# First expert layer of a macaron block: rows gathered by a slot table instead of scattered

## The chip, the cores and the metric

The kernel runs on one NeuronCore of a Trainium2 chip. The metric is the device time of one execution in microseconds (us), median of three runs. Engines are named as in the profile: PE is TensorE (PEld its weight loads), DVE VectorE, ACT ScalarE, POOL GpSimd, SP SyncE, which only issues DMAs here. L603 is line 603 of the kernel before, unless "after" stands with it.

## What is computed

The input is 8 batches of 512 tokens with 128 features (4096 tokens, 32 tiles of 128). Layer norm, experts, layer norm, attention, layer norm, experts again, each with a residual:

```
x = x + 0.5 * ffn(layernorm(x), gate_w, w1, w2)
x = x + attention(layernorm(x), Wq, Wk, Wv, Wo, head_scales, head_dirs)
x = x + 0.5 * ffn(layernorm(x), gate_w, w1, w2)

# ffn: 16 experts, 128 -> 512 -> 128, capacity 320, top 1
logits = tokens @ gate_w.T
top1 = argmax(logits); mask = one_hot(top1)
ranks = cumsum(mask, axis=0) - 1            # place of a token in its expert
mask = mask * (ranks < capacity)            # a token past the capacity is dropped
out = softmax(logits)[top1] * (gelu(row @ w1[e]) @ w2[e])     # 0 where dropped
```

A token's slot is 320 * expert + rank, one of 5120. The attention is causal with a window of 128, 4 sink keys and 8 heads of 16.

## The kernel before

All engines run hand-written programs that meet by semaphores. There are four stages.

**Routing.** Per batch of 4 tiles: `means` on DVE (L1060 statistics, L1063, L1065), `rstds` on POOL (L1331, a power), the shift on DVE (L1069), the normalised rows on ACT (L869), their transposes on PE (L552), a copy on ACT (L881), the logits on PE (L560), the one-hot choice on DVE (`r_route`, L1081 to L1095), the ranks on PE (L567, L569: a triangle of ones times the one-hots) and the slot numbers on DVE (`r_place`, L1101 to L1118). Then POOL scatters each token's row of 132 values (the raw x, mean, rstd, weight, token number) with one indirect DMA per tile (L1337) into the table `slots` in DRAM, which SP has filled with empty rows before.

**Experts, phase 0.** Eight pairs of experts, each of 640 slots in 5 columns of 128. SP loads a pair's rows (L480, L491) and, once, copies x in DRAM to `x1` (L483). DVE normalises the rows (`norm`, L1144, five instructions) to `en`; PE transposes (`turn_in`, L592), DVE copies (L1151, L1152); PE multiplies by w1 (`up`, L603) and w2 (`down`, L613) with ACT's gelu between (L913); PE turns back (`turn_back`, L627) and DVE adds weight times result to x (`add_back`, L1162, five). POOL scatters these rows by token number to `x1` (L1358). In PE's step for pair p the order is up(p,0), down(p-1,1), up(p,1), turn_in(p+1), down(p,0), turn_back(p-1).

**Attention.** SP waits for the last scatter and reloads x from `x1` (L520). Each engine then runs `step(b)` for b from -3 to 9, four tiles t in a step; while tile k = 4b + t is worked on, batch b+3 is normalised (statistics `astats`), batch b+2 projected and rotated (`rope` on POOL, `rotate` on DVE for the second half of batch 0, L436 to L439), bent (`bend`, DVE, L1219 to L1225), batch b+1 stacked into bf16 parts (`stack`, L1234 to L1244, in two halves), and the batches before are routed for the second expert layer. `maxima` (L1189) is DVE's largest part. The order on an engine is that in which step is written. The same routing code serves this stage, with its own scatters of 4 rows per batch.

**Experts, phase 1**, with scatters into the output, ends the kernel.

PE also runs `warm(n)` at the start of a stage: n multiplications of 128x512 whose result nobody reads (L541).

## Time and profile before

| | us |
|---|---|
| median of 3 runs (604.33 to 606.33) | 604.76 |
| the profiled execution | 605.69 |
| its span, first to last instruction | 603.7 |
| PE busy | 478.9 (79%) |
| DVE busy | 349.1 (58%) |
| ACT busy | 314.9 (52%) |
| POOL busy | 221.5 (37%) |
| chain that ended last: PE, DVE, issue | 47%, 24%, 10% |

The span is one execution; its own time is 2 us longer. In the chain, "issue" is time in which an engine waited for nothing that the profile shows. The trace names tiles without buffer numbers, so both expert layers and both routings share their lines.

### The profile page before, as it was taken

How to read it: one execution, taken by the hardware profiler on the slowest of the kernel's cores; microseconds unless marked ns; L12 is line 12 of the kernel's file. 1: busy time of each engine (PE TensorE's matmuls, PEld its weight loads, DVE VectorE, ACT ScalarE, POOL GpSimd, SP SyncE). 2: the span in 40 equal slices, each digit the busy share in tenths (PEclk: the TensorE clock that was granted, in tenths of full speed). 3: DMA queues.
4: the chain of work that ended last, by engine and by line, in shares of the span. 5: the costliest groups of instructions: out<-in, count | busy, mean ns of one | idle time of the engine just before them, and what ended most of it. 6: DMA issues, size and time to landing. Idle time of an engine off the chain costs nothing.

```text
span 603.7 us, 11660 instructions
## 1 busy us (share of the span) xinstructions
PE 478.9 (79%) x3083; PEld 315.5 (52%) x3083; DVE 349.1 (58%) x1826; ACT 314.9 (52%) x624; POOL 221.5 (37%) x265
## 2 busy tenths in 40 slices
PE   3555499999284889899898898999999936999980
PEld 2443167777133556565465555655665523777750
DVE  2676124433159777879879798888867342343320
ACT  3435054444144476776767768677676532444430
POOL 1677303545535050502325323252030341154462
PEclk9999999999786799989999999999899957999995
DMA  7811445554236000000000000000000012555520
GB/s 250 240 45 46 170 135 168 172 173 153 85 87 216 0 3 1 19 1 19 2 18 17 18 8 10 20 19 20 18 20 19 17 36 75 148 171 155 172 75 14
DMA packets 44831, 45.81 MB, mean 76 GB/s; under 512 B 4935, under 2 KB 34016, under 8 KB 44760
## 3 DMA queue, kind: packets, MB, share of 16 engines
q1 hardware_dynamic: 40184, 37.13, 20.2%
q0 software_dynamic: 4608, 8.22, 3.9%
q8 instruction: 17, 0.28, 0.2%
q14 instruction: 22, 0.18, 0.1%
HBM read 29.61 MB, written 19.17 MB: 81 GB/s over the span
## 4 chain that ended last, share of the span: by engine, by line
PE 47%; DVE 24%; issue 10%; DMA 6%; ACT 5%; POOL 4%; SPq 1%; DVEq 0%; POOLq 0%; ACTq 0%
PE b L613 11%; PE sc L603 11%; DVE junk L1189 9%; PE b L772 3%; PE sc L711 3%; POOL slots L1337 2%; PE b L683 2%; DMA rows<-slots 2%; ACT qT L1007 2%; DMA slots<-pay,slot_i 2%; PE b L592 2%; PE sc L737 2%; PE b L627 2%; PE b L552 1%; PE b L780 1%
## 5 line engine op out<-in xcount | busy, mean ns | idle before, releaser
L1189 DVE CUSTOM_DVE_ANT_0 junk<-sc,cht 128x256 bf16<-128x256 f32 (+1 forms) x256 | 82.1, 386 | 11.1 <-PE sc L711 9.9
L913 ACT ACTIVATE hT<-sc 128x320 f32<-128x320 f32 x128 | 56.0, 437 | 41.3 <-PE sc L603 30.3
L1337 POOL DMA_INDIRECT slots<-pay,slot_i x64 | 63.4, 990 | 36.9 <-issue 18.9
L603 PE MATMUL sc<-enT,w1s 128*128 128x320 f32 x256 | 74.0, 433 | 0.8 <-DVE enT L1152 0.4
L1383 POOL COPY vaug<-vall 128x64 f32<-128x64 f32 (+1 forms) x32 | 7.9, 250 | 181.6 <-PE b L780 108.1
L613 PE MATMUL b<-hT,w2s 128*128 128x320 f32 x256 | 73.9, 433 | 0.0
L772 PE MATMUL b<-probs,vaug 128*32 128x256 f32 x448 | 60.9, 386 | 0.0
L977 ACT ACTIVATE probs<-sc 128x1024 f32<-128x1024 f32 x48 | 49.1, 1023 | 20.7 <-PE sc L740 20.7
L1358 POOL DMA_INDIRECT x<-yrow,ytok x40 | 38.9, 972 | 56.5 <-DVE yrow L1162 46.8
L1144 DVE TENSOR_SCALAR en<-rows 128x128 f32<-128x128 f32 (+1 forms) x80 | 22.7, 372 | 63.8 <-DMA rows<-slots 63.5
L1358 POOL DMA_INDIRECT out<-yrow,ytok x40 | 38.9, 972 | 54.2 <-DVE yrow L1162 44.5
L603 PEld LDWEIGHTS sc<-enT,w1s 128*128 128x128 f32 x256 | 47.5, 190 | 19.8 <-issue 1.7
L613 PEld LDWEIGHTS b<-hT,w2s 128*128 128x128 f32 x256 | 47.4, 190 | 17.7
L920 ACT COPY yT<-b 128x320 f32<-128x320 f32 x32 | 13.6, 425 | 73.2 <-PE b L613 38.8
L737 PE MATMUL sc<-cht 128*128 128x512 bf16 (+1 forms) x128 | 45.8, 364 | 4.6 <-DVE mx L1189 3.8
L740 PE MATMUL sc<-qT,kT 108*128 108x256 bf16 x224 | 45.5, 276 | 0.0
L1162 DVE SCALAR_TENSOR_TENSOR yrow<-b,rows 128x128 f32<-128x128 f32 x80 | 22.3, 344 | 39.4 <-PE b L627 39.2
L969 ACT COPY qT<-b 96x1024 bf16<-96x1024 bf16 x32 | 32.2, 1007 | 18.8 <-PE b L691 18.8
L869 ACT ACTIVATE xn<-xall,nbias,rstd 128x128 f32<-128x128 f32 (+1 forms) x64 | 27.1, 485 | 27.0 <-DVE nbias L1069 27.0
L541 PE MATMUL sc<-cht 128*128 128x512 bf16 x42 | 15.2, 515 | 30.5 <-DMA slots<-pay,slot_i 18.5
L552 PE MATMUL b<-cft,xn 128*128 128x128 f32 x64 | 18.5, 388 | 21.7 <-ACT xn L869 21.7
L711 PE MATMUL sc<-kT,qT 96*128 96x256 bf16 (+1 forms) x256 | 32.5, 274 | 1.2 <-ACT kT L990 0.7
(142 smaller groups left out, 953.9 us busy)
## 6 DMA issues: line engine op xcount, KB each, us to landing
w1s<-in_L_ffn_w SPq DMA_DIRECT2D x32, 256.0 KB, 3.0
w2s<-in_L_ffn_w SPq DMA_DIRECT2D x32, 256.0 KB, 2.9
slots<-fresh SPq DMA_DIRECT2D x16, 330.0 KB, 4.5
rows<-slots SPq DMA_DIRECT2D x16, 330.0 KB, 3.4
xall<-in_L_attn_x SPq DMA_DIRECT2D x8, 256.0 KB, 4.0
xall<-x SPq DMA_DIRECT2D x8, 256.0 KB, 2.8
out<-xall SPq DMA_DIRECT2D x8, 256.0 KB, 2.3
slots<-pay,slot_i POOLq DMA_INDIRECT x64, 2.3
```

The costliest lines, as they stand in the source:

```text
L603: mm(hid[f], w1s[a][:, P * f:P * (f + 1)], enT[:, :, HALF * a:HALF * (a + 1)], start=True, stop=True).then_inc(e_hid, 1)
L613: last = mm(yps[a], w2s[a][:, f, :], hT[a][:, f, :], start=(f == 0), stop=(f == FC - 1))
L711: last = mm(bank[:, g, lo:2 * P], qT[0:KR, j, g, t, :], kT[0:KR, j, t - 1:t + 1, :] if t else kT[0:KR, j, t, :], start=(g == 0), stop=(g = ...
L737: mm(bank[:, lo:], identb, tab16["turned_window"].rearrange("p (b q) -> p b q", b=2)[:, lo:].unsqueeze(2).to_broadcast([P, 2 - lo, G, P]), ...
L740: last = mm(bank[:, kb], kT[:, j, t - 1 + kb, :], qT[:, j, :, t, :], start=False, stop=(kb == 1), skip_group_check=True)
L772: last = mm(b5[2 * HD * j:2 * HD * (j + 1), 0:G * P], vaug[:, t - 1 + kb, j, :], probs[t % 2][:, j, kb].rearrange("p g q -> p (g q)"), sta ...
L913: nc.scalar.activation(hT[a][:, f, :], hid[f], ACT.Gelu_apprx_tanh).then_inc(e_gelu, 1)
L969: nc.scalar.copy(qT[0:KR, :, :, td, :].rearrange("r k g q -> r (k g) q"), b4h[0:KR, :].rearrange("r (h q) -> r h q", h=H)).then_inc(q_copi ...
L977: nc.scalar.activation(probs[t % 2][:, 2 * h:2 * h + 2].rearrange("p j b g q -> p j (b g q)"), sc[h][:], ACT.Exp).then_inc(st_exp, 1)
L1189: ins = v.tensor_tensor_reduce(junk[:, H // 2 * h + i, lo:], sc[h][:, i // G, 2 * P * (i % G) + lo:2 * P * (i % G + 1)], tab16["window"][: ...
L1337: gp.indirect_dma_start(out=slots_d[phase], out_offset=bass.IndirectOffsetOnAxis(ap=slot_i[s][:, t:t + 1], axis=0), in_=pay[s][:, t, :], i ...
L1358: gp.indirect_dma_start(out=to, out_offset=bass.IndirectOffsetOnAxis(ap=ytok[u][:, c:c + 1], axis=0), in_=yrow[u][:, c, :], in_offset=None ...
```

## The change

Only the first routing, the first expert phase and the way its results reach x change; the arithmetic of attention and of the second expert phase stays.

**Routing in 4 groups of 8 tiles** (`d_` functions), all of x kept in SBUF, statistics, choice and slots over 8 tiles at once. The normalised rows `xn0` are stored to DRAM (`xn_rows`) by SP, four DMAs. No payload rows and no scatters. Instead each token's slot is split into lane (slot mod 128) and block (slot div 128, of 40). For each tile an instruction on POOL builds `lanes0` (128 x 128: the token number where the column is the token's lane, else 0; the last group's second half on DVE), one on DVE builds for 8 tiles `blocks0` (1 where the column is the token's block), and PE adds up lanes0 transposed times blocks0 over all 32 tiles in one bank of PSUM: the result, 128 lanes by 40 blocks, holds for each slot the token that fills it (`source`; 0 for an empty slot, whose result nobody reads).

**Experts, phase 0.** POOL gathers 128 normalised rows per indirect DMA by `source`, 40 in all, and waits before each pair but the first for the gathers of the one before. DVE's `norm` is one copy of 128x640; `put_back` copies the results from PSUM over the rows, unweighted, and SP stores them whole per pair to `y_rows`. A pair's 640 columns are now contiguous per expert. PE's warm-up is of 30 instead of 8.

**Attention.** No copy to x1, no reload. Per batch DVE writes the four slot columns as integers (`point_y`, first in its step at t = 0), POOL gathers four tiles from `y_rows` (`gather_y`, t = 0) and DVE adds weight times row to x (`add_y`, t = 1, four instructions) ahead of that batch's statistics. There is one buffer of indices and one of gathered rows. The empty slot rows for the second layer are written early, and the loop of `step` runs over b = 3, 4 instead of 2, 3, 4, the rest written out.

```diff
 # POOL, after the routing
+            for g in range(NG):
+                if g + 2 < NG:
+                    d_rstds(g + 2)
+                d_lanes_all(g)
+            pool.wait_ge(xn_out, 16 * NG)
+            pool.wait_ge(d_source, 1)
+            for a in range(PAIRS):
+                wait(pool, gathered, 16 * PC * a)
+                for c in range(PC):
+                    gp.indirect_dma_start(out=rows[:, a, c, 0:D], out_offset=None, in_=xn_d,
+                                          in_offset=bass.IndirectOffsetOnAxis(ap=source[:, PC * a + c:PC * a + c + 1], axis=0),
...
+            pool.wait_ge(y_out, 16 * PAIRS)
+            def gather_y(bb):
+                wait_apart(pool, y_idx, bb + 1)
+                for t in range(TB):
+                    gp.indirect_dma_start(out=ygot[:, t, :], out_offset=None, in_=y_d,
+                                          in_offset=bass.IndirectOffsetOnAxis(ap=yidx[:, t:t + 1], axis=0),
...
+                    if t == 0 and has(b + 3, B):
+                        gather_y(b + 3)
 # PE, routing
+            def d_place(g):
+                pe.wait_ge(d_blocks, g + 1)
+                for t in range(RG):
...
+                    last = mm(b7[:, 0:HI], lanes0[g % 2][:, t, :], blocks0[g % 2][:, t, :], start=(g == 0 and t == 0), stop=(g == NG - 1 and t == RG - 1), skip_group_check=True)
+            for g in range(NG):
+                if g + 1 < NG:
+                    d_turn(g + 1)
+                d_ranks(g)
+                if g + 1 < NG:
+                    d_logit(g + 1)
+                d_place(g)
 # DVE
+            for g in range(NG):
+                if g + 2 < NG:
+                    d_means(g + 2)
+                d_choose(g)
+                if g + 2 < NG:
+                    d_shift_of(g + 2)
+                d_slots(g)
+            dve.wait_ge(d_table, NG)
+            v.tensor_copy(source[:, :], b7[:, 0:HI]).then_inc(d_source, 1)
...
+                    if phase == 0:
+                        v.tensor_copy(en[:], rows[:, bass.ds(p, 1), :, 0:D].rearrange("p a c d -> p (a c) d")).then_inc(e_xn, PC)
+                        return
+                def put_back(p):
...
+                    v.tensor_copy(r[:, 0:4], b4[:, :].rearrange("p (c d) -> p c d", c=4)).then_inc(e_rows, 4)
+                    v.tensor_copy(r[:, 4], b5[:, 0:P]).then_inc(e_rows, 1)
...
+                    if t == 0 and has(b + 3, B):
+                        point_y(b + 3)
...
                     if t == 1:
                         if has(b + 3, B):
-                            dve.wait_ge(x1_in, (b + 4) * 16)
-
-                            wait(dve, a_xn, (b + 3) * TB)
+                            add_y(b + 3)
+                            wait_apart(dve, a_xn, (b + 3) * TB)
                             means((b + 3) * TB, astats, amv, aveps, a_var)
+            def add_y(bb):
+                dve.wait_ge(y_in, (bb + 1) * (16 * TB))
+                for t in range(TB):
...
+                    ins = v.scalar_tensor_tensor(xf, ygot[:, t, :], weight0[:, bass.ds(n, 1)], xf, ALU.mult, ALU.add)
 # SP
-            for b in range(B):
-
-                wait(sp, x1_in, 16 * b)
-                sp.dma_start(xall[:, TB * b:TB * (b + 1), :], x1_b[b]).then_inc(x1_in, 16)
+                def y_store(p):
+                    sp.wait_ge(e_rows, (p + 1) * PC)
+                    sp.dma_start(y_p[bass.ds(p, 1)].rearrange("a p c d -> p a c d"), rows[:, bass.ds(p, 1), :, 0:D]).then_inc(y_out, 16)
```

Two places show how instructions move. POOL at the start of the attention, from the last DMA of phase 0 to the rotation of batch 1's first half; before:

```order
L1358 DMA x<-yrow,ytok 4096x128 x10
L1331 TENSOR_TENSOR arstd<-aveps,cft 128x4 x2
L436 TENSOR_TENSOR roped<-qkv,cft 128x384
L437 TENSOR_TENSOR rtmp<-qkv,cft 128x24x8
L438 TENSOR_TENSOR rtmp<-qkv,cft 128x24x8
L439 TENSOR_TENSOR roped<-roped,rtmp 128x384
L1331 TENSOR_TENSOR arstd<-aveps,cft 128x4
L436 TENSOR_TENSOR roped<-qkv,cft 128x384
```

And after:

```order
L1553 DMA rows<-xn_rows,source 128x128 x40
L1562 DMA ygot<-y_rows,yidx 128x128 x4
L1520 TENSOR_TENSOR arstd<-aveps,cft 128x4
L1562 DMA ygot<-y_rows,yidx 128x128 x4
L1520 TENSOR_TENSOR arstd<-aveps,cft 128x4
L493 TENSOR_TENSOR roped<-qkv,cft 128x384
L494 TENSOR_TENSOR rtmp<-qkv,cft 128x24x8
L495 TENSOR_TENSOR rtmp<-qkv,cft 128x24x8
L496 TENSOR_TENSOR roped<-roped,rtmp 128x384
L1562 DMA ygot<-y_rows,yidx 128x128 x4
L1520 TENSOR_TENSOR arstd<-aveps,cft 128x4
L493 TENSOR_TENSOR roped<-qkv,cft 128x384
```

The gathers for batches 1 and 2 stand between batch 0's and batch 1's power and rotation.

DVE in the same stretch, from the end of batch 0's `bend` over the first half of its `stack` to batch 2's statistics; before:

```order
L1225 TENSOR_TENSOR rest<-roped,part 128x768
L1234 CAST part<-rest 128x768
L1238 TENSOR_TENSOR qs<-rest,part 128x16x16
L1239 TENSOR_TENSOR ks<-rest,part 128x8x16
...
L1060 BN_STATS astats<-xall 128x6 x4
L1063 BN_AGGR amv<-astats 128x2 x4
```

And after:

```order
L1400 TENSOR_TENSOR rest<-roped,part 128x768
L1490 CAST yidx<-slot 128x4
L1409 CAST part<-rest 128x768
L1413 TENSOR_TENSOR qs<-rest,part 128x16x16
L1414 TENSOR_TENSOR ks<-rest,part 128x8x16
...
L1498 SCALAR_TENSOR_TENSOR xall<-ygot,weight,xall 128x128 x4
L1161 BN_STATS astats<-xall 128x6 x4
L1164 BN_AGGR amv<-astats 128x2 x4
```

The indices of batch 2 are written only after batch 0 is bent, and the second half of batch 0's stack and its `maxima` follow behind the sum that needs these rows.

## Rows read from the trace of the kernel before

**Rows 1.** Windows: us, busy us of PE, PEld, DVE, ACT, POOL, then PEclk, DMA, GB/s

```profile
20.00:50.00 30.00, 16.86 (x81) 13.07 (x80) 19.43 (x138) 12.92 (x32) 23.53 (x24) 1.00 0.34 104
255.00:480.00 225.00, 205.32 (x1716) 129.09 (x1712) 175.52 (x981) 159.44 (x293) 65.53 (x90) 0.98 0.05 15
```

**Rows 2.** Chain that ended last, start of the experts: start us, us, what

```profile
68.48 3.67 DMA rows<-slots
72.16 7.55 DMA rows<-slots
80.14 1.36 PE b L592 x5
```

**Rows 3.** The chain, `down` of two pairs in a row

```profile
90.67 2.15 PE b L613 x8
...
100.38 2.16 PE b L613 x8
```

**Rows 4.** Timeline, first batch of the routing: start us, us, instruction

```profile
6.25 0.87 DVE L1060 BATCH_NORM_STATS2 stats<-xall 128x6 f32<-128x128 f32 x4
...
7.90 1.04 POOL L1331 TENSOR_TENSOR rstd<-veps,cft 128x4 f32<-128x4 f32 x1 [6.86 <-DVE veps L1065]
...
9.17 1.65 ACT L869 ACTIVATE xn<-xall,nbias,rstd 128x128 f32<-128x128 f32 x4 [2.69 <-DVE nbias L1069]
...
12.02 1.89 PE L560 MATMUL b<-gwT,xnT 128*128 128x16 f32 x8 [0.68 <-ACT xnT L881]
```

**Rows 5.** Groups by line and shape: busy us, mean ns of one

```profile
L438 POOL TENSOR_TENSOR rtmp<-qkv,cft 128x192 f32<-128x192 f32 x15 | 8.8, 586 | 0.0
...
L1383 POOL COPY vaug<-vall 128x64 f32<-128x64 f32 x20 | 5.0, 255 | 111.4 <-PE b L780 61.9 <-PE b L772 49.5
```

**Rows 6.** Timeline, a batch's logits on PE within the attention

```profile
271.31 1.06 PE L560 MATMUL b<-gwT,xnT 128*128 128x16 f32 x8 [0.22 <-DVE psd L1212]
```

**Rows 7.** The chain, end of the first experts and PE's warm-up

```profile
154.57 1.39 DVE yrow L1162 x5
...
160.30 0.97 POOL x L1358
...
161.57 2.15 DMA x<-yrow,ytok
...
166.56 3.57 PE sc L541 x8
```

**Rows 8.** Timeline, start of the attention, DVE and POOL

```profile
166.52 0.87 DVE L1060 BATCH_NORM_STATS2 astats<-xall 128x6 f32<-128x128 f32 x4 [10.01 <-DMA xall<-x]
...
169.17 0.16 DVE L1069 SCALAR_TENSOR_TENSOR anbias<-amv,arstd 128x4 f32<-128x4 f32 x1 [1.16 <-POOL arstd L1331]
...
174.03 1.00 POOL L436 TENSOR_TENSOR roped<-qkv,cft 128x384 f32<-128x384 f32 x1 [0.34 <-ACT vall L949]
...
178.51 0.26 DVE L1219 TENSOR_TENSOR dprod<-roped,dirs 128x96 f32<-128x96 f32 x1
...
181.48 0.56 DVE L1234 CAST part<-rest 128x768 bf16<-128x768 f32 x1
...
188.39 0.28 DVE L1189 CUSTOM_DVE_ANT_0 junk<-sc,cht 128x128 bf16<-128x128 f32 x1
```

**Rows 9.** Windows, DVE alone: us, busy us, PEclk, DMA, GB/s

```profile
178.50:192.00 13.50, 12.98 (x59) 0.73 0.71 246
281.00:300.00 19.00, 17.56 (x100) 1.00 0.06 15
```

**Rows 10.** Timeline, tile t = 0 and 1 of a batch in the attention

```profile
274.67 0.24 POOL L1383 COPY vaug<-vall 128x64 f32 x1 [9.29 <-PE b L780]
...
281.51 0.87 DVE L1060 BATCH_NORM_STATS2 astats<-xall 128x6 f32 x4
```

**Rows 11.** DMA issues: count, KB each, median us to landing

```profile
rows<-slots SPq DMA_DIRECT2D x16, 330.0 KB, 3.4
```

**Rows 12.** Scatters in the attention: ns min/median/max, first and last start us

```profile
L1337 POOL DMA_INDIRECT slots<-pay,slot_i x24: 966/973/1083, 303.2 to 475.7; - x24
```

413 lines of the change are left out of this document (280 added, 133 removed).

## The prediction

> **What bounds the kernel now.** I read the windows first, then the chain of waits through the three places that the change touches, then the timeline at each of them.
>
> In the routing PE is busy 16.9 of 30 us and POOL 23.5 [rows 1]. The first experts start late: the last scatter has landed at 68.48, pair 0's rows take 3.67 and pair 1's 7.55, and PE's transposes of pair 1, which stand ahead of down(0,0), begin at 80.14 [rows 2]. From there PE sets the pace: a pair takes 100.38 - 90.67 = 9.71 us [rows 3]. After the last turn_back come five products on DVE, the scatters, one each 1.27 us (160.30, 161.57), a landing of 2.15 [rows 7] and the reload; batch 0's statistics start at 166.52 [rows 8]. In the attention PE is the busier engine (205 of 225 us, DVE 176) [rows 1], but two stretches belong to DVE: 178.5 to 192, with 12.98 of 13.5 us busy, and in each batch one like 281 to 300, 17.56 of 19 [rows 9]. What is put there into DVE's order is paid.
>
> **1. Routing.** Removed are 32 scatters and the wait for their landing; added are, per group of 8, one-hot lanes on POOL, blocks on DVE and 8 products on PE. First group: before, the first logits ended at 12.02 + 1.89 = 13.9 [rows 4]. With 8 tiles instead of 4 the statistics add 1.3 us (0.87 and their aggregation), the power up to 1.0 (1.04 for 4 columns; whether it grows isn't shown), ACT's rows 1.65, the logits 1.89 [rows 4]; ACT's copy and 0.36 MB more ahead of the last table in the queue are some 1.3, an estimate: 13.9 + 7.1 = 21.0, with choice and transposes between the first ranks at about 22.
> A round on PE is then ranks 0.9, a wait for DVE's slots and the lanes, 8 place products, 8 transposes. DVE's nine linked operations from ranks to lane cost 2.3 (0.16 for a few columns, 0.28 for 128 [rows 8], and the links). A lane instruction is 128 columns of one input on POOL: below it lies the copy of 64 columns at 255 ns, above it two inputs of 192 at 586 [rows 5]; I take 0.45, so half a group is 1.8. A place product has the stationary operand of the logits and 40 moving columns for 16, and both are loads of 128x128: 8 tiles cost 2 x 1.89 = 3.8 at the routing's rate [rows 4], 2 x 1.06 = 2.1 at the attention's [rows 6]; transposes 2.2 and 1.1. A round is thus 0.9 + 2.3 + 1.8 + 3.8 + 2.2 = 11.0, or, when PE is fast, about 7.8, where DVE's 7.7 of statistics, choice and slots is the floor. Three rounds and a last one without transposes, with the first ranks at 22, give 22 + 33 + 8.8 = 63.8 in the one case, and 22 + 23.4 + 6.7 = 52 in the other. PE's work in a round is denser than now, so I take two slow rounds and then fast ones: 22 + 22 + 7.8 + 6.7 = 58.5 for the finished table.
> The rates are the clock's two levels by their effect: the trace grants 1.00 in both stretches [rows 1], yet one pass takes 236 ns in the routing and 132 in the attention [rows 4, 6].
> The Trainium skill (TensorE: Matmul & The Clock Gate, Part 1: The HAM clock gate) says that the array starts at half clock and that sustained activity releases it. By that rule alone the table would be there at 52, not 58.5; it is a rival below.
>
> **2. Start of the experts.** Five gathers at 1.27 us and a landing: 4 x 1.27 + 2.3 = 7.4. The landing of a gather isn't shown: it lies between the scatter's 2.15 [rows 7] and the 3.4 of a load of five times the size [rows 11]; being a transfer of the scatter's size, I take 2.3. Pair 1 waits for pair 0, so it is there at 58.5 + 2 x 7.4 = 73.3, DVE's copy makes it 73.9: against 80.14 that is **-6.2**. The 30 warm-up products take 3.57 / 8 = 0.45 each at the slow rate [rows 7]; if only the first 8 are slow, they end about with pair 0's gathers; slow throughout (13.4 us) they would put pair 1 near 79, 5 us later. Later pairs need 7.4 of 9.71, so they are hidden; without that cover each us above 9.71 would cost 6 us. DVE's shorter copies, the contiguous columns and the 8 stores lie beside PE: nothing. The stores of xn_rows and of the empty rows (12 DMAs) run beside rounds 3 and 4.
>
> **3. Hand-over.** Before, 154.57 to 166.52 = 11.95. Now two copies 1.0 (bounded by the five products' 1.39 [rows 7]), SP's store of 330 KB 3.4 [rows 11], four gathers 3 x 1.27 + 2.3 = 6.1, 0.1 between: 10.6. **-1.3**.
>
> **4. The start of the attention**, counted from batch 0's rows. Before: batch 0's maxima at 188.39 - 166.52 = 21.9 [rows 8]. Now, one after the other: add_y 1.2 (four products at 1.39 / 5 = 0.28, and a wait for the last), statistics, power and shift 2.8 (166.52 to 169.17 + 0.16 [rows 8]; 1.5 of it before the power): 4.0. Then the index copy 0.2 and batch 1's gathers 6.2: 10.4. add_y and statistics of batch 1: 13.1. POOL's power of batch 1 stands **ahead** of batch 0's rotation, which before began at 174.03, and now begins at 14.2 and takes its half 3.3 (1.0 + 2 x 0.586 + 1.0 [rows 5, 8]): 17.5. bend 181.48 - 178.51 = 3.0 [rows 8]: 20.5. Only now may batch 2's indices be written: 0.2 and 6.2 of gathers: 26.9, with the first half of the stack beside them. add_y, statistics: 29.6. From 181.48 to 188.39 lie 6.9 us, 1.5 of statistics, 5.4 of stack and shift; the second half and the shift are about 3.2 of these: 32.8. That is 32.8 - 21.9 = **+10.9**. All of it is DVE's order, and what is late next is bend of batch 1 (behind POOL's rotation, behind the same gathers) and so every later tile; PE and ACT wait.
>
> **5. Five more batches.** For batches 3 to 7 the gathers start behind the copy of 274.67 + 0.24 and land at 274.95 + 3.8 + 2.3 = 281.1, just ahead of 281.51, where the statistics start now [rows 10]: hidden, with 0.4 us to spare. The four sums, 1.2, lie in DVE's stretch: 5 x 1.2 = **+6.0**. point_y falls into DVE's wait at t = 0. Below, 5 x 0.6 = 3 if half is found again in waits; above, 5 x 1.6 if the gathers come 0.4 late.
> Here a rule speaks against the change. The trace shows POOL's 24 scatters in the attention, with DVE's casts and copies of fp32 going on, at 966 to 1083 ns, median 973 [rows 12]. The Trainium skill (SBUF — State Buffer, SBUF: two separate sides) says that while DVE copies fp32 within SBUF in its fast mode, POOL cannot write its descriptors. By that rule each gather that meets a cast or copy would be longer by up to the copy's own time, some 0.6 a batch as an estimate, and the five batches would cost 9 instead of 6; the row shows hardly any such lengthening.
>
> **Sum:** -6.2 - 1.3 + 10.9 + 6.0 = +9.4. Against the profiled execution that is 605.69 + 9.4 = 615.1; the median of the runs lies 0.9 below it, so 604.76 + 9.4 = **614.2**. The second experts keep their own path and cost nothing new.
>
> **The rivals.**
> - *PE goes fast early*: the table at 52 instead of 58.5, -6.5: 607.7. For it, the denser products; against it, the 236 ns that hold through the whole routing now. Chance 0.17.
> - *Lanes or gathers are dear*: a POOL tensor operation with two scalars at 0.7 instead of 0.45 lengthens each round by 1 to 2 us, and gathers that land after 3.3 add 1 us at four waits: +7, 621. Only bounds speak on either. Chance 0.15.
> - *Gathers set the experts' pace*: a pair's five would have to take 10.7 instead of 7.4; then 6 pairs add 1 us each: 620. The scatters' spacing is against it. Chance 0.04.
> - *Faster than before*: PE, 205 of 225 busy, sets the attention's pace, and DVE's later start at batch 0 is taken up in the waits of DVE for PE between batches 0 and 2; place, the first two batches; price, 4 instead of 10.9, and 2 instead of 6 in the later ones. Sum -1.5, 603; together with an early clock 597. It decides if maxima of batch 0, though late, isn't what PE waits for. Against it, 12.98 of 13.5 us busy on DVE up to exactly that point. Chance 0.10.
> - *The forecast*, 609 to 619: chance 0.54.
>
> **How the numbers follow.** A measurement of this kernel can tell 0.3%, 1.8 us, from no change. Faster takes most of the fourth rival: 0.08. Same, its rest and the low end of the first, 0.07. Slower 0.85. The range: low end, the table at 52, the start of the attention at 9, later batches at 3: -12.7 - 1.3 + 9 + 3 = -2, 602.8; high end, the table at 64 (-0.8), 12 for the start with slower gathers, 8 for the batches: -0.8 - 1.3 + 12 + 8 = +18, 622.7. I take 603 to 623, which leaves out most of the fourth rival and the tails.
>
> **What would show it.** The profile after should have `source` written by DVE near 58 (52 to 64); lane instructions at about 0.45 us; the transposes of pair 1 near 74 and pairs 9.7 apart; gathers 1.27 apart; between batch 0's statistics and its maxima some 33 us from the landing of its rows, with two waits of DVE for gathers, 6 us each from the index copy; and batches some 1.2 us longer than now. The forecast is wrong if DVE doesn't wait for batches 1 and 2, if the batches keep their length, or if the table comes after 64.

## The result, and the profile after

The changed kernel takes **635.88 us** (median of 10 runs, 632.72 to 639.2) against 606.3 for the kernel before in the same session (10 runs, 602.34 to 610.4): ratio **1.0484**, 95% interval 1.0447 to 1.0521. That is 29.6 us slower where 9.4 were forecast and 18 were the end of the range. The direction is right, the size is wrong by a factor of three. The profiled execution is at 637.86 us with a span of 636.1, so the two profiled spans are 32.4 us apart, and what follows accounts for that difference.

The page first: busy time by engine, and the chain that ended last by engine.

```profile
PE 502.8 (79%) x3165; PEld 334.4 (53%) x3165; DVE 347.1 (55%) x1716; ACT 309.4 (49%) x609; POOL 246.5 (39%) x289
...
PE 34%; DVE 23%; issue 16%; POOL 13%; DMA 8%; ACT 4%; POOLq 0%; SPq 0%; DVEq 0%; ACTq 0%
```

In the kernel before, PE held 47% of that chain and POOL 4%. POOL has become a part of the path, with its lanes and its gathers.

**Where the time went.** One place per stage, found in both traces, gives the bookkeeping. DVE's product `vsink` occurs once a batch, so its starts are a clock of the attention.

| place | before | after | behind by | this stage | forecast |
|---|---|---|---|---|---|
| transposes of pair 1 | 80.14 | 90.06 | +9.9 | +9.9 | -6.2 |
| results of the last pair leave PSUM | 154.57 | 165.40 | +10.8 | +0.9 | 0 |
| batch 0's rows are there | 166.52 | 176.47 | +10.0 | -0.9 | -1.3 |
| maxima of batch 0 | 188.39 | 211.46 | +23.1 | +13.1 | +10.9 |
| `vsink` of batch 0 | 204.65 | 228.04 | +23.4 | +0.3 | 0 |
| `vsink` of batch 5 | 388.45 | 422.43 | +34.0 | +10.6 | +6.0 |
| `vsink` of batch 7 | 455.68 | 488.56 | +32.9 | -1.1 | 0 |

The last column adds up to the forecast's +9.4; the first row alone is 16 us off.

**The routing.** Timeline of one round, group 1, on DVE, POOL and PE:

```profile
37.68 0.17 DVE L1264 CAST lane<-whole 128x8 f32<-128x8 int32 x1
...
37.96 6.58 POOL L502 TENSOR_SCALAR lanes<-cft,lane 128x128 f32<-128x128 f32 x8 [5.07 <-DVE lane L1264]
...
41.57 1.90 PE L666 MATMUL b<-blocks,lanes 128*128 128x40 f32 x8 [2.58 <-POOL lanes L502]
44.59 1.93 PE L666 MATMUL b<-blocks,lanes 128*128 128x40 f32 x8 [1.11 <-POOL lanes L502]
...
48.17 0.69 PE L654 MATMUL b<-onehot,cht 128*128 128x128 bf16 x8
...
48.99 0.29 DVE L1254 TENSOR_TENSOR place<-b,base 128x128 f32<-128x128 f32 x1 [8.29 <-PE b L654]
```

Eight lanes take POOL 6.58 us, and PE waits for POOL ahead of both halves of `place`. Behind the lanes come the second half (1.9), transposes, ranks and DVE's 2.35 of slots: 51.34 - 37.96 = 13.4 us for this round. The ranks of the four groups begin at 21.52, 34.77, 48.06 and 59.69 us: two rounds of 13.3, then one of 11.6, which has no transposes, since those of a group stand ahead of the ranks of the group before it and the last group has none behind it. `source` is written at 70.28 (58.5 was forecast). What a lane costs on the two engines shows in the view of the tile:

```profile
L502 POOL TENSOR_SCALAR lanes<-cft,lane x28: 783/792/1140, 24.7 to 65.7; 128x128 f32<-128x128 f32 x28
L502 DVE TENSOR_SCALAR lanes<-cft,lane x4: 340/368/406, 63.5 to 64.3; 128x128 f32<-128x128 f32 x4
```

**The experts.** Pair 0's first gather is issued at 71.50, pair 1's at 80.92, when pair 0's last has landed: 9.4 us a pair where 7.4 were forecast. This is the timeline there:

```profile
71.50 1.28 POOL L1553 DMA_INDIRECT rows<-xn_rows,source  x1 [5.01 <-issue]
...
80.27 0.82 DVE L1306 COPY en<-rows 128x640 f32<-128x640 f32 x1 [7.71 <-DMA rows<-xn_rows,source]
80.92 1.00 POOL L1553 DMA_INDIRECT rows<-xn_rows,source  x1 [2.91 <-DMA rows<-xn_rows,source]
```

**The start of the attention**, DVE and POOL, from the sum of batch 0 to its maxima; it answers to [rows 8]:

```profile
176.47 1.14 DVE L1498 SCALAR_TENSOR_TENSOR xall<-ygot,weight,xall 128x128 f32<-128x128 f32 x4 [9.48 <-DMA ygot<-y_rows,yidx]
...
181.35 1.07 POOL L1562 DMA_INDIRECT ygot<-y_rows,yidx  x1 [1.08 <-DVE yidx L1490]
...
187.87 1.14 DVE L1498 SCALAR_TENSOR_TENSOR xall<-ygot,weight,xall 128x128 f32<-128x128 f32 x4 [7.33 <-DMA ygot<-y_rows,yidx]
...
199.79 1.14 POOL L1562 DMA_INDIRECT ygot<-y_rows,yidx  x1 [4.67 <-DVE yidx L1490]
...
206.43 1.14 DVE L1498 SCALAR_TENSOR_TENSOR xall<-ygot,weight,xall 128x128 f32<-128x128 f32 x4 [5.07 <-DMA ygot<-y_rows,yidx]
...
211.46 0.28 DVE L1364 CUSTOM_DVE_ANT_0 junk<-sc,cht 128x128 bf16<-128x128 f32 x1
```

The two waits of DVE for gathers are there, 7.3 and 5.1 us, and so is POOL's wait of 4.7 us for an index copy that stands behind `bend`. From landing to maxima: 35.0 us.

**The later batches.** Windows from `vsink` to `vsink`, batches 1 to 4, of the kernel before:

```profile
239.40:276.30 36.90, 33.89 (x275) 21.98 (x275) 29.90 (x161) 26.22 (x49) 9.31 (x14) 0.95 0.03 8
276.30:313.90 37.60, 33.13 (x280) 20.85 (x279) 31.51 (x171) 26.82 (x51) 13.51 (x18) 1.00 0.05 15
313.90:351.40 37.50, 33.30 (x280) 20.77 (x280) 31.68 (x171) 26.82 (x51) 13.48 (x18) 1.00 0.05 14
351.40:388.40 37.00, 33.28 (x280) 20.81 (x281) 31.63 (x171) 26.80 (x51) 13.50 (x18) 1.00 0.05 15
```

and of the changed one:

```profile
263.20:301.90 38.70, 34.12 (x276) 21.08 (x276) 31.54 (x165) 26.17 (x49) 13.75 (x19) 0.96 0.05 15
301.90:342.40 40.50, 35.32 (x280) 22.04 (x281) 32.69 (x176) 26.90 (x51) 17.51 (x23) 0.92 0.07 21
342.40:382.70 40.30, 34.39 (x280) 21.60 (x281) 33.13 (x177) 26.77 (x51) 17.43 (x23) 0.96 0.07 21
382.70:422.40 39.70, 34.53 (x280) 21.30 (x279) 32.83 (x175) 26.72 (x51) 16.82 (x22) 0.96 0.07 20
```

DVE has 1.2 to 1.6 us more to do, as forecast, but a batch is 1.8 to 2.9 longer, PE is busy up to 2.2 us longer with the same products, and the mean granted clock of TensorE (the column behind POOL's), before 1.00 in three of the four, is 0.92 to 0.96 in all. The timeline of one such batch, DVE, POOL and PE around the sums:

```profile
269.38 1.14 DVE L1498 SCALAR_TENSOR_TENSOR xall<-ygot,weight,xall 128x128 f32<-128x128 f32 x4 [0.80 <-DMA ygot<-y_rows,yidx]
...
273.27 0.98 POOL L493 TENSOR_TENSOR roped<-qkv,cft 128x384 f32<-128x384 f32 x1
273.32 1.00 DVE L1418 COPY ks<-part 128x192 bf16<-128x192 bf16 x1
...
274.77 0.28 DVE L1425 TENSOR_TENSOR xall<-b,xall 128x128 f32<-128x128 f32 x1
...
275.10 0.35 PE L820 MATMUL b<-kT,qT 96*128 96x4 bf16 x8 [2.39 <-DVE xall L1425]
```

A window of 3 us behind it:

```profile
276.00:279.00 3.00, 2.80 (x11) 1.22 (x12) 2.90 (x18) 1.22 (x2) 2.92 (x5) 0.50 0.29 87
```

DVE waits 0.8 us for rows, sums for 1.1, does the statistics and a half of the stack, and only then frees the bank for which PE has been waiting for 2.39 us. One copy of that stack takes 1.00 us beside POOL's product of 128x384, where the same copy takes 0.20 alone, and the next one 0.61 instead of 0.18: 1.2 us of the 2.39. In the three later batches PE waits 2.93, 2.64 and 2.54 us, with such a copy in each. Behind the pause the granted clock is 0.50, the level of 1.2 GHz, and the array is back at 2.4 GHz 3.4 us later (6.8 us in the second of the batches). The wait, the sums, the held copy and a stretch of PE at half rate are thus all there. What each is worth isn't shown by this trace: a stretch of 3.4 us at half rate also lies in the first window of the kernel before (0.95), whose batch isn't long for it.

### The profile page after: what moved, and what is told of

The parts are those of the page before. It is cut to its first block, busy times and chain, and to the rows that moved or that the text cites. A ratio compares the mean times of both kernels' runs of the same rounds, so it can differ in the third digit from the quotient of the medians.

```text
span 636.1 us, 11265 instructions
## 1 busy us (share of the span) xinstructions
PE 502.8 (79%) x3165; PEld 334.4 (53%) x3165; DVE 347.1 (55%) x1716; ACT 309.4 (49%) x609; POOL 246.5 (39%) x289
## 4 chain that ended last, share of the span: by engine, by line
PE 34%; DVE 23%; issue 16%; POOL 13%; DMA 8%; ACT 4%; POOLq 0%; SPq 0%; DVEq 0%; ACTq 0%
DVE junk L1364 7%; PE b L710 7%; PE sc L700 6%; DMA rows<-xn_rows,source 4%; PE b L869 4%; POOL lanes L502 4%; POOL rows L1553 3%; DMA ygot<-y_rows,yidx 3%; POOL ygot L1562 2%; PE sc L834 2%; PE sc L837 2%; PE sc L808 1%; PE b L622 1%; ACT qT L1108 1%; PE b L877 1%
## 5 line engine op out<-in xcount | busy, mean ns | idle before, releaser
L869 PE MATMUL b<-probs,vaug 128*32 128x256 f32 x448 | 62.3, 393 | 0.0
L1553 POOL DMA_INDIRECT rows<-xn_rows,source x40 | 40.2, 1005 | 38.2 <-DMA rows<-xn_rows,source 20.4
L1562 POOL DMA_INDIRECT ygot<-y_rows,yidx x32 | 33.2, 1039 | 43.9 <-DMA y_rows<-rows 25.0
L837 PE MATMUL sc<-qT,kT 108*128 108x256 bf16 x224 | 46.8, 283 | 0.0
L1526 POOL DMA_INDIRECT slots<-pay,slot_i x32 | 31.9, 996 | 24.7 <-DVE slot_i L1219 13.9
L603 PE MATMUL sc<-cht 128*128 128x512 bf16 x64 | 23.2, 527 | 20.0 <-DMA ygot<-y_rows,yidx 11.3
L1108 ACT COPY qT<-b 12x1024 bf16<-12x1024 bf16 x32 | 32.2, 1005 | 1.9 <-PE b L844 1.1
L869 PEld LDWEIGHTS b<-probs,vaug 128*32 128x32 f32 x448 | 20.9, 111 | 21.4 <-issue 8.6
L966 ACT ACTIVATE xn<-xall,nbias,rstd 128x128 f32<-128x128 f32 (+1 forms) x64 | 26.7, 485 | 10.1 <-DVE nbias L1170 5.7
```

Source lines behind the costliest of these rows:

```text
L837: last = mm(bank[:, kb], kT[:, j, t - 1 + kb, :], qT[:, j, :, t, :], start=False, stop=(kb == 1), skip_group_check=True)
L869: last = mm(b5[2 * HD * j:2 * HD * (j + 1), 0:G * P], vaug[:, t - 1 + kb, j, :], probs[t % 2][:, j, kb].rearrange("p g q -> p (g q)"), sta ...
L1108: nc.scalar.copy(qT[KR:KR + MR, :, :, tc, :].rearrange("r k g q -> r g k q"), b6h[KR:KR + MR, 0:G * P].rearrange("r (g q) -> r g q", g=G). ...
L1553: gp.indirect_dma_start(out=rows[:, a, c, 0:D], out_offset=None, in_=xn_d, in_offset=bass.IndirectOffsetOnAxis(ap=source[:, PC * a + c:PC ...
L1562: gp.indirect_dma_start(out=ygot[:, t, :], out_offset=None, in_=y_d, in_offset=bass.IndirectOffsetOnAxis(ap=yidx[:, t:t + 1], axis=0), bou ...
```

## The experiments

Each ratio is to the kernel before, run in the same session; the changed kernel stands at 1.0484.

**1. Lanes shared by two engines** (e1_lanes_split).

```diff
 # PE, place
-                        if g == NG - 1 and t:
-                            pe.wait_ge(d_lanes_v, 1)
-                        else:
-                            pe.wait_ge(d_lanes, 2 * g + t // 4 + 1)
+                        pe.wait_ge(d_lanes if t else d_lanes_v, g + 1)
 # DVE, every group
+                d_lanes_of(v, g, 0, d_lanes_v)
 # POOL, every group
-                d_lanes_of(gp, g, 0, d_lanes)
-                if g < NG - 1:
-                    d_lanes_of(gp, g, 1, d_lanes)
+                d_lanes_of(gp, g, 1, d_lanes)
```

> Edit: of each group's eight one-hot lanes DVE builds the first four (0.29 us each by its own four of the last group) and POOL the last four, side by side, instead of POOL all eight one after the other (6.6 us). Theory A (the table came late because eight lanes at 0.82 us stand in each round): the two halves of place are ready 2.3 and 3.4 us after the slots, a round is then 0.9 + 3.6 (logits) + 3.8 (place) + 1.9 (transposes) = 10.2 to 11.3 instead of 13.3, the table stands at 62 to 64 instead of 70.3, and the kernel is 6 to 8 us shorter, 628 to 630. Rival B (PE at its slow rate sets the round, and the lanes lie beside its work): the round stays within 0.5 us of 13.3, the kernel within 2 us of its 636. Rival C (DVE's new 1.2 us per group delays its choice of the next group): the round shrinks by under 1 us.

Measured: 626.28 us, ratio 1.0345 (1.0295 to 1.0396), some 8 us less. The timeline of a round:

```profile
45.05 3.53 POOL L502 TENSOR_SCALAR lanes<-cft,lane 128x128 f32<-128x128 f32 x4 [6.79 <-DVE lane L1261]
45.60 1.17 DVE L502 TENSOR_SCALAR lanes<-cft,lane 128x128 f32<-128x128 f32 x4
...
46.91 3.66 PE L663 MATMUL b<-blocks,lanes 128*128 128x40 f32 x16 [0.90 <-DVE lanes L502]
```

`place` now runs through in one piece, a round takes 10.3 to 10.5 us (`place` at 26.14, 36.59, 46.91), and `source` is there at 59.2 instead of 70.3. Theory A holds, and its gain was even under-estimated: 11 us of the table's lateness were the order and the engine of the lanes. PE's passes are as slow as before (3.57 us for the 16 of the logits), though PE is now busy 23.0 of the 24.9 us from 26.0 to 50.9. So the round is now PE's own work at that rate.

The attention's order is as in the changed kernel, so its batches are a second look at the later ones above. No copy is held there, and PE waits only 1.0 to 1.7 us for the addition, yet three of the four batches have a stretch at 1.2 GHz behind it (3.4, 6.8 and 3.4 us). The fourth has none and still takes 38.7 us, against 37.0 in the kernel before:

```profile
372.60:411.30 38.70, 33.30 (x280) 20.81 (x280) 32.55 (x175) 26.83 (x51) 16.98 (x22) 1.00 0.07 20
```

**2. Two pairs of gathers in flight** (e2_two_in_flight).

```diff
-                wait(pool, gathered, 16 * PC * a)
+                wait(pool, gathered[a % 2], 16 * PC * (a // 2))
 # DVE, norm
-                        dve.wait_ge(gathered, (p + 1) * (16 * PC))
+                        dve.wait_ge(gathered[(u + 1) % 2], (j + u + 1) * (16 * PC))
```

> Edit: the row gathers of an experts' pair wait for the pair two back instead of the pair just before, so two pairs are in flight. Theory (a pair's five gathers, 5.2 us of issues and a landing of over 3, take 9.3 to 10 us one after the other, which lies at or over PE's 9.71, and pair 1 waits for the whole of it): pair 1's rows are there 6.5 us after pair 0's instead of 9.3, the transposes of pair 1 begin at 87 instead of 90, later pairs run ahead of PE at 6.5 to 7 us each, PE's pair is 9.6 to 9.7 us, and the kernel is 3.5 to 5 us shorter. Rival (PE's own work sets the pace from pair 1 on): only pair 1 comes earlier if at all, pairs 9.7 to 10 apart as now, 0 to 2 us shorter. Rival (descriptors of two pairs collide in the queue and landings grow from 3.2 to over 5): no gain, or slower.

The copies of pair 0 and pair 1 start at 79.83 and 85.76, 5.9 us apart instead of 8.9; the landings have not grown (2.5/3.2/4.2 us, least, median and most, against 2.5/3.2/4.3), and later pairs are ahead of PE. From `source` to batch 0's rows it is 101.8 us instead of 106.2: the theory holds in the trace, with -4.4. The runs themselves don't tell it from the changed kernel: 632.59 us, ratio 1.0472 (1.0426 to 1.0518), though the profiled span is 629.5. One batch of its attention, the third of the four, is of use below: it waits 0.9 us for rows, has the sums, PE waits 1.5 us for the addition, and it is 39.8 us long (37.5 in the kernel before) with the clock at 1.00 all through:

```profile
336.42:376.18 39.76, 33.32 (x280) 20.81 (x280) 32.87 (x176) 26.85 (x51) 17.59 (x23) 1.00 0.07 21
```

**3. PE kept busy in the routing** (e6_filled_routing).

```diff
+            def fill(g, n):
+                for _ in range(n):
+                    mm(sc[g % 2][:, 1, :], identb, cht[:, 0:512], start=True, stop=True)
...
             def d_place(g):
+                fill(g, 8)
                 pe.wait_ge(d_blocks, g + 1)
```

> Edit: products of no use fill PE's idle time in the routing, 8 of 512 columns ahead of the first transposes, 8 ahead of each group's first half of place and 4 ahead of its second. Theory (the two fast rounds that the forecast counted on did not come because PE idled between its pieces; with PE busy it goes to the fast rate): one pass of place and logits takes 0.12 us instead of 0.24, a round is 6.6 (lanes) + 1.0 + 1.0 + 0.5 + 2.3 = 11.4 instead of 13.3, the table stands at about 63, and the kernel is 5 to 7 us shorter. Rival A (the rate stays, whatever PE is given): the fillers only get in the way, the table up to 3 us later, the kernel 0 to 4 us longer. Against the lanes' theory it says nothing: their 6.6 us stay in either case.

Measured: 633.45 us, ratio 1.0488 (1.0439 to 1.0537), no difference. PE did go to the fast rate in the first and third group and in half of the second, and fell back in between. Timeline, `place`:

```profile
28.74 1.05 PE L673 MATMUL b<-blocks,lanes 128*128 128x40 f32 x8
...
42.55 1.93 PE L673 MATMUL b<-blocks,lanes 128*128 128x40 f32 x8 [1.08 <-POOL lanes L502]
...
55.89 1.08 PE L673 MATMUL b<-blocks,lanes 128*128 128x40 f32 x8 [0.93 <-POOL lanes L502]
```

From lanes to lanes the rounds take 11.3, 13.5 and 10.5 us instead of 13.3, 13.4 and 11.6. So a round at the fast rate is 1 to 2 us shorter, as expected (11.4), and the 6.6 us of the eight lanes stay in it. But `source` comes at 68.7 instead of 70.3: of the 3.2 us won until then, the last group gave 1.6 back, since its fillers stood in the way of its second half. The "5 to 7 us" of the expectation are wrong because the fast rate came for parts of the routing only, and because of this last group.

**4. The sums left out** (e5_no_sums), for batches 3 to 7.

```diff
                 dve.wait_ge(y_in, (bb + 1) * (16 * TB))
+                if not isinstance(bb, int) or bb > 2:
+                    return
```

> Left out: the weighted sums of the first expert layer for batches 3 to 7 (four products a batch on DVE); the wait for the gathered rows stays, and all gathers are still issued. Theory (a batch of the steady attention is 2.75 us longer than before, of which the sums are 1.2 and the rest the wait for gathers that land late): the batches shorten by 1.2 to 1.4, the kernel by 6 to 7 us, and DVE still waits about 1 us a batch for the gathers. Rival (the wait takes the place of the sums, since both end in the same statistics): under 3 us in all. Rival (POOL's gathers, which stand ahead of its power and rotation, are what lengthens the batch): under 2 us, DVE's later waits for POOL grow.

Measured: 634.65 us, ratio 1.049 (1.044 to 1.0541), no gain, against an expected 6 to 7 us. But the windows, batches 1 to 3, say something else than "hidden":

```profile
262.70:299.60 36.90, 32.74 (x275) 20.67 (x276) 30.20 (x161) 26.31 (x49) 13.83 (x19) 1.00 0.05 15
299.60:337.60 38.00, 33.06 (x281) 20.88 (x281) 31.46 (x173) 26.86 (x51) 17.55 (x23) 1.00 0.08 22
337.60:383.20 45.60, 37.92 (x280) 23.47 (x279) 31.70 (x173) 27.17 (x53) 18.50 (x24) 0.88 0.07 20
```

The first two batches are 1.8 and 2.5 us shorter than with the sums, more than the 1.2 of the sums themselves, and within 0.4 us of the kernel before. The clock stays at 1.00, no copy is held, and PE waits at most 0.9 us for the addition. The third gives everything back. In it DVE stands still for 2.9 us ahead of `yidx` and 1.6 us within the maxima, with nothing in the profile that it waits for, PE pauses 3.6 us, and the clock is low for 17 us. No other trace has this, and what it is stays open. So this run shows what two batches cost, and is no measure of the whole.

**5. Own places for the gathered rows, indices written once** (e3_own_buffers), and, in **e4_gathers_ahead**, the gathers of batches 1 and 2 also moved ahead of the rotation. The rows go to `xn0`, which nobody needs any more.

```diff
-            link(v.memset(ygot[:], 0.0))
+            v.tensor_copy(yidx[:, :], slot0[:, :]).then_inc(y_idx, 1)
...
+                    if t == 0 and isinstance(b, int) and b == -3:
+                        gather_y(0)
+                        gather_y(1)
...
                         rstds(b + 3, aveps, arstd, a_var, a_rstd)
+                        if isinstance(b, int) and b == -3:
+                            gather_y(2)
```

The last two hunks are e4_gathers_ahead alone. In both kernels the gathers of batches 3 to 7 stand in steps 0 to 2, at t = 0 and t = 2.

> Edit: the indices of all 32 tiles are written once in the routing and each batch's gathered rows have a place of their own (the rows of xn, no longer needed by then), so no gather waits for an index copy; POOL's order at the start of the attention is unchanged. Theory (each of the two waits for an index copy, 1.1 and 4.7 us of POOL's idle time, stands in the chain to the maxima of batch 0): gather(1) starts 1 us and gather(2) 5 to 6 us earlier, batch 0's maxima come 29 to 30 us after the landing of batch 0's rows instead of 35.0, the kernel is 5 to 7 us shorter. Rival (the chain is the landing of rows and the statistics alone): under 2 us at that point.

> Edit: as e3_own_buffers, and the gathers of batches 1 and 2 are also moved ahead in POOL's order: batch 1's right behind batch 0's, batch 2's behind the power of batch 0, all ahead of the rotation. Theory (4 and 8 us of gathers stand one after the other with the statistics, since each batch's gathers wait for the batch before): the rows of batch 1 are there at 182.5 instead of 187.9 and those of batch 2 at about 187.5, so that DVE waits for neither; the maxima of batch 0 come 24 to 26 us after the landing of batch 0's rows instead of 35.0, near the 21.9 of before plus the 1.2 us sums; in the later batches DVE's wait of 0.8 to 1.1 us for gathered rows is gone and with it a fall of the granted clock; the kernel is 12 to 16 us shorter, about 620. Rival (POOL is what is late: its gathers now delay the power and the rotation by as much): 3 to 6 us shorter, and DVE waits for POOL where it waited for the gathers. Rival (PE takes over the pace from batch 0 on): the maxima earlier by 10 us, the end by under 5.

From the landing of batch 0's rows to its maxima: 206.27 - 176.40 = 29.9 us in e3_own_buffers, and 202.22 - 176.49 = **25.7** in e4_gathers_ahead, against 35.0 and before 21.9. For this stretch both expectations hold. The order on POOL in e4_gathers_ahead, timeline:

```profile
178.94 1.00 POOL L1562 DMA_INDIRECT xn<-y_rows,yidx  x1 [0.30 <-issue]
179.96 1.05 POOL L1517 TENSOR_TENSOR arstd<-aveps,cft 128x4 f32<-128x4 f32 x1
...
181.59 1.14 DVE L1495 SCALAR_TENSOR_TENSOR xall<-xn,weight,xall 128x128 f32<-128x128 f32 x4 [0.38 <-DMA xn<-y_rows,yidx]
...
187.34 2.05 DVE L1170 SCALAR_TENSOR_TENSOR anbias<-amv,arstd 128x4 f32<-128x4 f32 x1 [2.85 <-POOL arstd L1517]
```

DVE hardly waits for rows any more (0.38 us), but 2.85 us for the power, which stands behind gathers: the rival was right in part. The kernel gains only 7 us of the 12 to 16 (626.89, ratio 1.0367, 1.0327 to 1.0406; e3_own_buffers 630.27 in its one run). One batch took back 5 to 6 us: 252.94 to 295.84 is 42.9 us, and e3_own_buffers has one of 43.3.

**6. All together, with fillers** (e8_all_filled), **and with the sums spread** (e9_sums_spread).

The diff is e9_sums_spread's against e8_all_filled. It makes two changes: where the sums stand on DVE, and where the gathers of batches 3 to 7 stand on POOL.

```diff
+                    if t == 0 and has(b + 3, B) and not (isinstance(b, int) and b + 3 < 5):
+                        link(sum_y(b + 3, 3), wait_apart)
+                    if t and has(b + 4, B) and not (isinstance(b, int) and b + 4 < 5):
...
+                        sum_y(b + 4, t - 1)
                     if has(f, TILES):
                         add(f)
...
 # POOL
-                    if t == 0 and isinstance(b, int) and b == 0:
+                    if t == 2 and isinstance(b, int) and b == -1:
                         gather_y(3)
-                    if t == 0 and isinstance(b, int) and b in (1, 2):
-                        gather_y(3 + 2 * b)
-                    if t == 2 and isinstance(b, int) and b in (0, 1):
-                        gather_y(4 + 2 * b)
+                    if t == 0 and isinstance(b, int) and b == 0:
+                        gather_y(4)
+                    if t == 2 and isinstance(b, int) and b in (0, 1, 2):
+                        gather_y(5 + b)
```

> Edits together: lanes split between DVE and POOL, two pairs of row gathers in flight, the gathers of the attention ahead with places of their own, and products of no use in PE's waits of the routing (12 ahead of the first transposes, 4 or 8 ahead of place). Theory (four separate causes, each a stage of its own): -9 of the lanes, -3.5 of the two in flight, -14 of the gathers ahead; and the fillers, worth 1 us where POOL's lanes set the round, are worth 4 to 7 with lanes split, since PE's own 10.2 us then are the round: the table at 52 to 56 instead of 59.2. Sum: 635.9 - 9 - 3.5 - 14 - 5 = 604, which is the time of the kernel before. Rival (gains overlap, or the later batches' sums keep their clock falls): 610 to 616.

> Edit: as e8_all_filled, and from batch 5 on the four sums of a batch no longer stand together ahead of its statistics but one by one ahead of the addition of each tile, where DVE waits for PE. Theory (the sums cost because they lie in the one stretch of a batch where PE waits for DVE; elsewhere DVE has idle time): 1.2 us and a fall of the clock less in each of three batches, 3 to 6 us shorter than e8_all_filled, about 599 to 601, faster than the kernel before. Rival (DVE's time is paid wherever it lies): within 1 us of e8_all_filled.

Measured: 614.45 us, ratio 1.0134 (1.0091 to 1.0177), and 613.02, ratio 1.0131 (1.0097 to 1.0165). So 21 us of the 29 are explained, and the table gains nothing from fillers here either (58.8 against 59.2). Between the two kernels there is no difference, against the theory, but the pair doesn't test the sums alone, since the gathers moved too. Both have long batches again: 43.1 us (e8_all_filled), 42.8 and 42.1 (e9_sums_spread). Timeline of e9_sums_spread in the first of these:

```profile
261.36 1.00 POOL L1574 DMA_INDIRECT xn<-y_rows,yidx  x1 [0.31 <-issue]
262.38 1.05 POOL L1531 TENSOR_TENSOR rstd<-veps,cft 128x4 f32<-128x4 f32 x1
263.47 0.16 DVE L1173 SCALAR_TENSOR_TENSOR nbias<-mv,rstd 128x4 f32<-128x4 f32 x1 [3.07 <-POOL rstd L1531]
...
265.15 0.30 PE L894 MATMUL b<-cft,on 128*128 128x128 f32 x1 [3.49 <-ACT kT L1094]
```

The power of the second routing stands on POOL behind four gathers (the code at t = 2), DVE waits 3.07 us for it, ACT's copy comes late through DVE, PE pauses 3.49, and the clock is low for 6.8 us. That power runs from step 1 on. e3_own_buffers, e4_gathers_ahead and e8_all_filled have one group of gathers just ahead of one, a wait of DVE of 3.1 us there and one long batch; e9_sums_spread has two groups, waits of 3.1 and 2.7 us, and two long batches. That second long batch may hide what the spread sums gain.

**7. Gathers where nobody waits for POOL** (e10_placed), **and the same with the sums together** (e11_placed_together).

```diff
-                            gather_y(2)
+                            gather_y(2, (0, 1, 2))
...
-                    if t == 2 and isinstance(b, int) and b == -1:
-                        gather_y(3)
-                    if t == 0 and isinstance(b, int) and b == 0:
-                        gather_y(4)
-                    if t == 2 and isinstance(b, int) and b in (0, 1, 2):
-                        gather_y(5 + b)
+                        if isinstance(b, int) and b == -2:
+                            gather_y(2, (3,))
+                            gather_y(3)
+                    if t == 0 and (not isinstance(b, int) or b in (0, 1, 2, 3)):
+                        gather_y(b + 4 if isinstance(b, int) else 7)
```

> Edit: as e9_sums_spread, but in POOL's order no batch of gathers stands ahead of a power that DVE waits for. The three gathers that stood at t = 2, ahead of the power of the second routing, go to t = 0 behind the copy of vaug; of batch 2's four gathers one goes behind the rotation of batch 0, and batch 3's follow it there, where POOL had 9 us of nothing to do. Theory (in e4, e8 and e9 the batches with gathers at t = 2 last 42 to 43 us, the others 36 to 38, because DVE waits 3 us for the power behind the gathers, PE 3.5 us for DVE, and the granted clock then falls for 7 to 10 us): no batch of more than 38.5 us, two batches 5 to 6 us shorter each, the kernel at 601 to 604, level with or just ahead of the kernel before. Rival (the long batches come from PE's pauses elsewhere): one or two batches over 41 us stay, 610 to 613.

> Edit: as e10_placed, but the four sums of every batch stand together ahead of its statistics, as in the changed kernel. Theory (the sums' own price is 1.2 us a batch where PE waits for DVE; the other 1.5 us of a batch's 2.75 are the wait for late gathers and the fall of the clock behind it, both gone here): three batches 1.0 to 1.5 us longer than in e10_placed, the kernel 3 to 4.5 us longer. Rival (each sum standing together still brings a fall of the clock): 2.5 to 3 us a batch, 8 us. Rival (they are hidden): no difference.

e10_placed: **602.6 us, ratio 0.9954 (0.9931 to 0.9977)**. No batch is over 37.4 us: the theory holds, and the gain over e9_sums_spread is 10 us. e11_placed_together: 604.03, ratio 0.998 (0.9957 to 1.0004). Its windows, batches 1 to 4:

```profile
241.00:277.80 36.80, 32.77 (x277) 20.66 (x277) 30.93 (x165) 26.22 (x49) 13.55 (x19) 1.00 0.05 16
277.80:314.80 37.00, 33.00 (x281) 20.83 (x280) 32.40 (x176) 26.82 (x51) 17.57 (x23) 1.00 0.08 23
314.80:351.90 37.10, 32.94 (x280) 20.76 (x279) 32.54 (x175) 26.75 (x51) 16.57 (x22) 1.00 0.07 22
351.90:388.90 37.00, 33.06 (x282) 20.89 (x282) 32.36 (x176) 26.88 (x51) 13.44 (x18) 1.00 0.05 16
```

DVE has 31 to 32.5 us of work, within 0.7 us of the changed kernel, with the sums ahead of the statistics, yet the batches are no longer than before the change. The rows are there in time, no power is late, and the clock stays at 1.00. How PE's waits for DVE's addition (`xall`) compare between 240 and 390 us, from the view of waits (us in total, times, longest), in the changed kernel:

```profile
PE b L820 <- DVE xall L1425: 8.0, 3, 2.9
```

in e5_no_sums, which keeps the waits for rows but not the sums:

```profile
PE b L820 <- DVE xall L1425: 1.1, 2, 0.9
```

and in e11_placed_together, which keeps the sums but not the waits:

```profile
PE b L823 <- DVE xall L1427: 1.4, 1, 1.4
```

The kernel before has no such wait there. Taking either away leaves waits of 1.4 us at most at this place, with no low clock behind them (the low clock in the third batch of e5_no_sums stands behind a wait elsewhere). That is no proof that the clock makes the difference: PE's waits in e1_lanes_split and e2_two_in_flight are hardly longer (1.0 to 1.7), and there the batches are long both with and without a fall of the clock. Spreading the sums is worth 1.4 us by the medians, and the intervals of the two ratios overlap, where 3 to 4.5 were expected.

**8. Without the fillers** (e12_no_fillers).

> Edit: as e10_placed, without the products of no use in the routing. Theory (with lanes split, PE's own work at the slow rate is the round, and the fillers bought at most parts of rounds at the fast rate: the table stood at 59.4 with them and at 59.2 in e1_lanes_split without): the table at 59 to 60.5, the kernel within 1.5 us of e10_placed. Rival (the fillers carry a fast clock into the first experts): pair 0 and 1 are later by 2 us or more and the kernel 2 to 4 us longer.

**601.41 us, ratio 0.9936 (0.9912 to 0.9961)**, `source` at 59.5. Its profiled span is 600.6; batch 0's maxima begin at 188.06, as in the kernel before (188.39), and one batch has 3.4 us at 1.2 GHz. The fillers are worth nothing; this simpler kernel beats both the changed one, by 33 us (1.0484 against 0.9936 of some 605), and the one before, by 0.4 to 0.9%.

## Why the prediction was wrong, step by step

**Step 1, the table at 58.5: wrong by 11.8 us (70.3), and the largest miss.** Two errors, and a smaller one. The round was built with "half a group" of lanes at 0.45 us, 1.8 in all, and then eight tiles of `place` at PE's pace. In truth the second half of `place` waits for the eighth lane, and a lane is 0.82 us from one to the next, so that a term of 1.8 + 3.8 is 6.6 + 1.9, 2.9 us more. A round with transposes takes 13.3 instead of 11.0. In the last group POOL's four lanes take 3.5 us instead of 1.8, and it takes 10.6 in all instead of 8.8. The third round takes 11.6 instead of 11.0: the sum gave it 2.2 us of transposes that it doesn't have, which hid most of its lanes. With the first ranks 0.5 us earlier than the forecast's 22, that makes 6.5 us more than the all-slow case of 63.8.
The other error is the clock, the 5.3 us between 58.5 and 63.8: "two slow rounds and then fast ones" rested on the place products making PE's work denser, and no round was fast. Why not stays open. PE paused 2.6 and 1.1 us in each of the first three, but that alone isn't the reason: in e1_lanes_split it paused at most 0.9 us, was busy 23.0 of 24.9 us, and stayed at the slow rate all the same.
The rule of the Trainium skill that was weighed there (TensorE: Matmul & The Clock Gate, The HAM clock gate) is not borne out by e1_lanes_split; in e6_filled_routing, with fillers, the fast rate did come in two of the four groups. The estimate of 52 by that rule was also too low for its lanes: the fast rounds of e6_filled_routing took 11.3 and 10.5 us, where at most 7.8 were reckoned.

**Step 2, pair 1 two gathers of 7.4 us behind the table: wrong by 4.4.** From the first issue to the fifth it is 5.5 us (5.1 forecast), the fifth lands 3.2 later where 2.3 was taken from the scatters, POOL's next issue comes 0.7 behind that, and the very first 1.2 behind `source`. The direction "later pairs are hidden" held, with 0.9 us lost: the pairs are 9.7 to 10.1 us apart instead of 9.71 [rows 3]. e2_two_in_flight shows that the wait for the pair before was the main reason: without it pair 1 comes 5.9 us behind pair 0 instead of 8.9.

**Step 3, the hand-over: right**, 11.07 us against 10.6 and 11.95 before.

**Step 4, the start of the attention: right in mechanism and nearly in size**, 35.0 against 32.8 forecast. Serial gathers, POOL's power ahead of the rotation, index copy behind `bend`: all there. Missing were the 0.8 us from the end of an index copy to the first gather (twice), landings of 2.5 to 2.6 instead of 2.3, and DVE held up by POOL, below (`anbias` 0.96 us, and DVE's half of the rotation begins only behind it). They put batch 2's rows 3.1 us later than forecast, of which the rest of the stack and the shift, shorter than reckoned, took 0.9 back. e3_own_buffers and e4_gathers_ahead undo it: -5.1 us for the indices and buffers, -4.2 for the order.

**Step 5, five batches at 1.2 us: wrong, 10.6 instead of 6.0.** The step "hidden, with 0.4 us to spare" fell: the gathers start 0.55 us behind the copy of `vaug`, land a little later each, and DVE waits 0.8 to 1.9 us. The step "the sums lie in DVE's stretch, and what is put there is paid" fell as well, for e11_placed_together has them there and its batches are no longer than those of the kernel before. The wait alone (e5_no_sums, two batches) costs at most 0.4 us and the sums alone (e11_placed_together) nothing; both together cost 1.8 to 2.9 us a batch. The bound given, "5 x 1.6 if the gathers come 0.4 late", had the wait in it and was too low by 2.6. Beyond that the cause is open in part. The sum had no term for the clock or for a copy held by POOL, and both are in the trace. But neither is needed for a long batch: the one of e2_two_in_flight has no held copy and a clock of 1.00, and is 2.2 us longer than the same one of the kernel before, where DVE's two delays make 0.9 + 1.1.
The rule of the Trainium skill on ports (SBUF — State Buffer, SBUF: two separate sides) gave 9 us for this term, nearer to 10.6 than my 6.0, but not by its mechanism: the gathers of the attention take 1.0 us each (median 1005 ns, against 973 for the scatters [rows 12]), and e11_placed_together has as many of them beside as many copies at no cost.

**What no step had:** the end, from `vsink` of batch 6 to that of batch 7, is 1.1 us shorter; it isn't explained.

**The rivals.** "Lanes or gathers are dear" was right in both of its prices (0.7 and 3.3 were named, 0.82 and 3.2 measured) and had a chance of 0.15; its 621 fell short because it charged 1 to 2 us a round and kept the fast rounds. "Gathers set the experts' pace" came true with 0.9 us instead of 6: a pair's five gathers and POOL's next issue take 9.4 us, and 10.7 were needed. The early clock and the faster case didn't happen. The range failed since its high end took the all-slow table with cheap lanes: the unknown price of the most repeated new instruction went in by its middle, and its upper bound of 0.586 wasn't carried through all eight in a row.

## What to carry to other kernels

Where a new instruction is repeated in a loop whose consumer waits for the last of them, multiply by all of them, with the upper bound, on the engine that does them; and ask first whether another engine does the same at a third of the price. Gathers and the small operations that others wait for (here a power of 1 us) share POOL's queue: what stands ahead of them there is paid by DVE, ACT and PE in turn, so give gathered rows a place of their own and issue them early, at a point of the queue where nobody waits. When two small delays meet in one stretch, measure them together: here each alone was nearly free and both cost 2 to 3 us a batch. With the same table, gathers and sums, placed otherwise, this kernel takes 601.4 us instead of 635.9.
